# Adding the experts' rows to the output by accumulating scatters

## The diff under test

`choice_rows`, its zeroing, its load into `y12` and the function `combine` go. SyncE stores the residual `x_sb` of each batch to `out` as soon as it is there. The scatter of the expert rows goes straight to `out` with an addition in the DMA; it waits for the four stores, and from the second expert on for the landing of all scatters before it, since two experts can hold rows of the same token. As a row of `y_sb` must now be gated before it leaves, each token's row in `slot_rows` carries its batch's gate row too (260 floats instead of 132): GpSimd copies it into `routed` once a batch, and VectorE's product of expert result and slot weight becomes two instructions, one a slot tile, that multiply by that gate row as well. `slot_rows` is preset in four DMAs instead of two, and the last piece of `xs` lies in the room of `q_op`.

```diff
@@ -53,8 +53,9 @@
     SLOTS = NE * CAP
     SC = SLOTS // P
     CC = CAP // P
-    TOKEN, FIRST, W1, W2 = range(E, E + 4)
-    ROW = E + 4
+    GATE = E
+    TOKEN, FIRST, W1, W2 = range(2 * E, 2 * E + 4)
+    ROW = 2 * E + 4
     NOWHERE = 2 * N
     QT = HU * TB
     LEAD = QT + 12
@@ -77,11 +78,11 @@
 
     x_v = x.rearrange("b (t p) e -> p (b t) e", p=P)
     out_v = out.rearrange("b (t p) e -> p (b t) e", p=P)
+    out_rows_v = out.rearrange("b s e -> (b s) e")
 
     q_stack = nc.dram_tensor("q_stack", (B, QK_ROWS, H * S), BF16, kind="Internal").ap()
     k_stack = nc.dram_tensor("k_stack", (B, QK_ROWS, H * S), BF16, kind="Internal").ap()
     slot_rows = nc.dram_tensor("slot_rows", (SLOTS, ROW), F32, kind="Internal").ap()
-    choice_rows = nc.dram_tensor("choice_rows", (2 * N, E), F32, kind="Internal").ap()
 
     with ExitStack() as ctx:
         def sb(name, shape, dt=F32):
@@ -181,24 +182,21 @@
         gate_abs = qk_rest[:, 0, :, :].rearrange("p w s -> p (w s)").rearrange("p (b j e) -> p b j e", j=2, e=E)
         gate_sgn = hT[:, :, :].rearrange("p w s -> p (w s)").rearrange("p (b j e) -> p b j e", j=2, e=E)
         probs_room = room(probs[:, :, :, :], "rhs")
-        xs = probs_room[:, 0:SC * ROW].rearrange("p (k r) -> p k r", r=ROW)
+        PC = SC // PIECES
+        q_room = room(q_op[:, :, :, :], "ghs").bitcast(F32)
+        xs = [(probs_room[:, i * PC * ROW:(i + 1) * PC * ROW] if i < PIECES - 1 else q_room[:, 0:PC * ROW]
+               ).rearrange("p (k r) -> p k r", r=ROW) for i in range(PIECES)]
         part_room = room(qk_part[:, :, :, :, :], "bnws").bitcast(F32)
         WSIZE = NE * FH
         up_sb = part_room[:, 0:WSIZE].rearrange("p (n f) -> p n f", f=FH)
         gt_sb = part_room[:, WSIZE:2 * WSIZE].rearrange("p (n f) -> p n f", f=FH)
         dn_sb = part_room[:, 2 * WSIZE:3 * WSIZE].rearrange("p (n f e) -> p n f e", f=FC, e=E)
         y_sb = room(qk_rest[:, :, :, :], "iws").rearrange("p (k e) -> p k e", e=E)
-        y12 = room(qk[:, :, :, :], "bws").rearrange("p (k t e) -> p k t e", k=2, e=E)
         xn_room = room(xn[:, :, :], "te")
         gate = xn_room[:, 0:2 * FC * CAP].rearrange("p (i s) -> p i s", i=2)
         hid = xn_room[:, 2 * FC * CAP:4 * FC * CAP].rearrange("p (i f s) -> p i f s", i=2, f=FC)
-        sq_room = room(sq[:, :, :, :], "iws")
-        FILL = 4 * S
-        NCLEAR = 2 * N * E // (P * FILL)
-        zeros = sq_room[:, 0:FILL]
-        NEMPTY = 2
+        NEMPTY = 4
         empty_rows = xn_room[:, 0:SC // NEMPTY * ROW].rearrange("p (k r) -> p k r", r=ROW)
-        ysum = sq_room[:, 0:S * B].rearrange("p (b t e) -> p b t e", b=B, e=E)
         hT_room = room(hT[:, :, :], "is")
         xT = hT_room[:, 0:2 * CAP].rearrange("p (i s) -> p i s", i=2)
         second = sb("second", [P, SC])
@@ -257,7 +255,6 @@
         s_scat = [sem(f"s_scat{i}") for i in range(2)]
...
@@ -297,8 +294,7 @@
...
@@ -328,22 +324,6 @@
             _, _, t0, t1, bank = job
             return ps[:, bank, t0 * width:t1 * width]
 
-
-        POOL_SHARE = ((1, (0, TB)), (B - 1, (0, 1)))
-        DVE_SHARE = ((0, (0, TB)),) + tuple((b, (0, TB)) for b in range(2, B - 1)) + ((B - 1, (1, TB)),)
-
-        def combine(eng, ops, n, b, t0, t1):
-
-
-            tiles = slice(b * TB + t0, b * TB + t1)
-            step = ysum_ok if ops is nc.vector else ysum_pool
-            y = ysum[:, b, t0:t1, :]
-            eng.wait_ge(s_y[b], 32)
-            ops.tensor_tensor(y, y12[:, 0, tiles, :], y12[:, 1, tiles, :], ALU.add).then_inc(step, 1)
-            eng.wait_ge(step, 2 * n + 1)
-            ops.tensor_tensor(y, y, mod_row[:, b, 3:4, :].broadcast_to([P, t1 - t0, E]), ALU.mult).then_inc(step, 1)
-            eng.wait_ge(step, 2 * n + 2)
-            ops.tensor_tensor(y, y, x_sb[:, tiles, :], ALU.add).then_inc(fin_ok[b], t1 - t0)
 
         block = ctx.enter_context(nc.Block())
 
@@ -396,6 +376,11 @@
                         h0 = g * HU + i * HS
                         sp.dma_start(op[i * SIDE:i * SIDE + QK_ROWS, g, :, :].rearrange("p j s -> p (j s)"),
                                      stack[b, :, h0 * S:(h0 + HS) * S]).then_inc(s_load[g], 16)
+
+            def store_x1(b, n):
+
+                sp.wait_ge(x1_ok, n)
+                sp.dma_start(out_v[:, b * TB:(b + 1) * TB, :], x_sb[:, b * TB:(b + 1) * TB, :]).then_inc(s_out[b], 16)
 
             def load_max(b, g, i):
 
@@ -433,13 +418,12 @@
                         load_max(b + 1, 0, 0)
                     if (b, g) == (0, 1):
 
-                        sp.wait_ge(empty_ok, 2)
+                        sp.wait_ge(empty_ok, 1)
                         er = slot_rows.rearrange("(a p k) r -> a p k r", a=NEMPTY, p=P)
                         for a in range(NEMPTY):
                             sp.dma_start(er[a], empty_rows[:, :, :]).then_inc(s_clear, 16)
-                        zr = choice_rows.rearrange("(a p r) e -> a p (r e)", p=P, r=FILL // E)
-                        for a in range(NCLEAR):
-                            sp.dma_start(zr[a], zeros).then_inc(s_clear, 16)
+                    if g == 2 and b > 0:
+                        store_x1(b - 1, b)
                     if b < B - 1:
                         if g == 0:
                             store(b + 1)
@@ -452,23 +436,16 @@
                                       (dn_sb, w_out.rearrange("n (f p) e -> p n f e", p=P)))[g - 1]
                             sp.dma_start(to, of).then_inc(s_ew, 16)
 
+            store_x1(B - 1, B + 1)
             for i in range(2):
                 sp.wait_ge(s_scat[i], B // 2 * (16 * 2 * TB))
             for i in range(PIECES):
-                chunks = slice(i * EP * CC, (i + 1) * EP * CC)
-                sp.dma_start(xs[:, chunks, :], slot_rows.rearrange("(k p) r -> p k r", p=P)[:, chunks, :]
+                chunks = slice(i * PC, (i + 1) * PC)
+                sp.dma_start(xs[i][:, :, :], slot_rows.rearrange("(k p) r -> p k r", p=P)[:, chunks, :]
                              ).then_inc(s_xs[i], 16)
-            sp.wait_ge(s_back, 16 * SC)
-            cr = choice_rows.rearrange("(k t p) e -> p k t e", k=2, p=P)
-            for b in range(B):
-                for k in range(2):
-                    sp.dma_start(y12[:, k, b * TB:(b + 1) * TB, :], cr[:, k, b * TB:(b + 1) * TB, :]
-                                 ).then_inc(s_y[b], 16)
-            for b in range(B):
-                sp.wait_ge(fin_ok[b], TB)
-                sp.dma_start(out_v[:, b * TB:(b + 1) * TB, :], ysum[:, b, :, :]).then_inc(s_out[b], 16)
             for b in range(B):
                 sp.wait_ge(s_out[b], 16)
+            sp.wait_ge(s_back, 16 * SC)
 
 
         @block.gpsimd
@@ -522,7 +499,6 @@
 
             pool.wait_ge(ht_mm, B)
             pool.wait_ge(var_mm, B)
-            nc.gpsimd.memset(zeros, 0.0).then_inc(empty_ok, 1)
             link(nc.gpsimd.memset(empty_rows[:, :, :], 0.0))
             nc.gpsimd.memset(empty_rows[:, :, TOKEN:TOKEN + 1], float(NOWHERE)).then_inc(empty_ok, 1)
 
@@ -579,6 +555,8 @@
                     pool.wait_ge(token_ok, b - 1)
                     nc.gpsimd.tensor_scalar_add(routed[:, i, :, TOKEN], routed[:, i, :, TOKEN], float(2 * S)
                                                 ).then_inc(token_ok, 1)
+                nc.gpsimd.tensor_copy(routed[:, i, :, GATE:GATE + E],
+                                      mod_row[:, b, 3:4, :].broadcast_to([P, TB, E])).then_inc(gate_row_ok, 1)
 
             def rows(job):
 
@@ -595,6 +573,7 @@
             def scatter(job):
                 b, n, t0, t1, _ = job
                 pool.wait_ge(h2_ok, n + 1)
+                pool.wait_ge(gate_row_ok, b + 1)
                 pool.wait_ge(token_ok, max(1, b))
                 pool.wait_ge(w2_ok, n + 1)
                 pool.wait_ge(dest_ok, n + 1)
@@ -606,7 +585,7 @@
                             in_=routed[:, b % 2, t, :], in_offset=None,
                             bounds_check=SLOTS - 1, oob_is_err=False).then_inc(s_scat[b % 2], 16)
 
-            pool.wait_ge(s_clear, 16 * (NEMPTY + NCLEAR))
+            pool.wait_ge(s_clear, 16 * NEMPTY)
             for b in range(1, B + 1):
                 if b < B:
                     for g in range(G):
@@ -620,15 +599,18 @@
                     for job in jobs:
                         step(job)
 
+            for b in range(B):
+                pool.wait_ge(s_out[b], 16)
             for e in range(NE):
                 pool.wait_ge(slotw_ok, e // EP + 1)
                 pool.wait_ge(dn_ok, e + 1)
+                if e > 0:
+                    pool.wait_ge(s_back, 16 * CC * e)
                 for k in range(e * CC, (e + 1) * CC):
                     nc.gpsimd.indirect_dma_start(
-                        out=choice_rows, out_offset=bass.IndirectOffsetOnAxis(ap=back[:, k:k + 1], axis=0),
-                        in_=y_sb[:, k, :], in_offset=None, bounds_check=2 * N - 1, oob_is_err=False).then_inc(s_back, 16)
-            for n, (b, tiles) in enumerate(POOL_SHARE):
```

(29 more changed lines are left out.)

## The program it belongs to

```python
x = x + ga * attention(layernorm(x) * (1 + ca) + sa)
h = layernorm(x) * (1 + cb) + sb
...
out = jnp.zeros((N + 1, D))                    # N = B * S = 2048 tokens, D = 128
for e in range(N_EXPERTS):                     # 8 experts, at most 256 tokens of each
    tok, slot = jnp.nonzero(top_ids == e, size=CAPACITY, fill_value=(N, 0))
    w = probs_pad[tok, slot][:, None]
    xin = x_pad[tok]
    a, b = xin @ W[e], xin @ V[e]
    y = a * (b * jax.nn.sigmoid(b)) @ W_out[e]
    out = out.at[tok].add(y * w)
x = x + gb * out[:N]
```

## Where the time went without the edit

| | |
|---|---|
| device time, median of 3 runs | 336.58 us (335.15 to 343.7) |
| profiled execution, its own time | 334.79 us |
| its span in the trace | 332.8 us |
| TensorE busy | 276.0 us (83%) |
| VectorE busy | 238.7 us (72%) |
| ScalarE busy | 182.3 us (55%) |
| GpSimd busy | 134.4 us (40%) |
| mean granted TensorE clock | 0.92 |
| scatters into `choice_rows` (GpSimd) | 16, 15.5 us busy |

### Profiler output for the unedited kernel

One profiled execution on the slowest core, in us unless ns is written; L12 is line 12 of the kernel. 1 busy time (PEld: TensorE's weight loads), 2 busy tenths in 40 slices (PEclk: granted clock), 3 DMA queues, 4 the chain that ended last, 5 costly groups with the idle time before them and its releaser, 6 DMA issues.

```text
span 332.8 us, 5178 instructions
## 1 busy us (share of the span) xinstructions
PE 276.0 (83%) x1622; PEld 112.0 (34%) x1622; DVE 238.7 (72%) x632; ACT 182.3 (55%) x355; POOL 134.4 (40%) x157
## 2 busy tenths in 40 slices
PE   6767979989998998989898999899898988999200
PEld 6332312212221221312131222122222887899100
DVE  5888897899988569898879978988923570254125
ACT  2534536768776367866767956767888230232000
POOL 6229459990009203106401302800405766056634
PEclk9798995999998589999999979999999979999855
DMA  7255000657101611010271514510000000401193
GB/s 205 77 167 184 2 1 0 216 211 281 56 21 53 203 47 41 16 53 28 82 226 44 178 37 154 147 68 1 0 4 8 17 4 14 130 33 46 44 269 109
DMA packets 30026, 28.93 MB, mean 87 GB/s; under 512 B 4975, under 2 KB 24878, under 8 KB 29744
## 3 DMA queue, kind: packets, MB, share of 16 engines
q1 hardware_dynamic: 27792, 26.16, 24.7%
q0 software_dynamic: 1536, 2.05, 1.8%
q10 hardware_dynamic: 672, 0.40, 0.4%
HBM read 15.12 MB, written 14.52 MB: 89 GB/s over the span
## 4 chain that ended last, share of the span: by engine, by line
PE 49%; DVE 24%; issue 8%; ACT 6%; DMA 5%; POOL 5%; SPq 1%; POOLq 0%; ACTq 0%; DVEq 0%
PE ps L1357 14%; DVE neg_max L905 12%; PE ps L1345 11%; PE ps L1330 9%; ACT probs L753 4%; POOL choice_rows L627 4%; DVE xn L840 2%; PE ps L1270 2%; DMA qk<-choice_rows 2%; PE ps L1369 2%; PE ps L1301 2%; PE ps L1291 1%; POOL slot_rows L604 1%; DVE max_pair L915 1%; PE ps L1383 1%
## 5 line engine op out<-in xcount | busy, mean ns | idle before, releaser
L905 DVE TENSOR_REDUCE neg_max<-ps 128x1 f32<-128x512 f32 x256 | 161.5, 682 | 14.0 <-PE ps L1330 13.7
L753 ACT ACTIVATE probs<-ps 128x512 f32<-128x512 f32 x256 | 138.6, 599 | 52.7 <-PE ps L1345 51.7
L1330 PE MATMUL ps<-k_op,q_op 54*128 54x512 bf16 x256 | 86.3, 404 | 16.8 <-DVE neg_max L905 14.7
L1345 PE MATMUL ps<-q_op,k_op 56*128 56x512 bf16 x256 | 88.5, 399 | 2.2 <-DMA q_op<-max_part 2.0
L1357 PE MATMUL ps<-probs,v_op 128*32 128x512 f32 x512 | 72.3, 638 | 3.3 <-ACT probs L753 3.3
L604 POOL DMA_INDIRECT slot_rows<-routed,dest x32 | 31.7, 990 | 57.7 <-DVE dest L1074 49.1
L1345 PEld LDWEIGHTS ps<-q_op,k_op 56*128 56x128 bf16 x256 | 20.1, 95 | 67.1 <-ACT probs L753 51.7
L1330 PEld LDWEIGHTS ps<-k_op,q_op 54*128 54x128 bf16 x256 | 19.2, 94 | 58.4 <-DVE neg_max L905 53.5
L1301 PE MATMUL ps<-ident 128*128 128x128 f32 x191 | 26.7, 304 | 3.1 <-POOL ident L478 1.6
L1301 PEld LDWEIGHTS ps<-ident 128*128 128x128 f32 x191 | 25.0, 159 | 4.1 <-issue 2.6
L569 POOL TENSOR_SCALAR minus_mean<-mv 128x4 f32<-128x4 f32 (+1 forms) x5 | 1.2, 241 | 55.5 <-DVE var_eps L963 55.4
(11 more groups left out here) (171 smaller groups left out, 311.6 us busy)
## 6 DMA issues: line engine op xcount, KB each, us to landing
q_op<-q_stack SPq DMA_DIRECT2D x32, 108.0 KB
k_op<-k_stack SPq DMA_DIRECT2D x32, 108.0 KB
choice_rows<-sq SPq DMA_DIRECT2D x2, 1024.0 KB, 7.0
qk<-choice_rows SPq DMA_DIRECT2D x8, 256.0 KB, 4.3
q_stack<-qk_part SPq DMA_DIRECT2D x4, 384.0 KB, 2.5
k_stack<-qk_part SPq DMA_DIRECT2D x4, 384.0 KB, 2.6
slot_rows<-xn SPq DMA_DIRECT2D x2, 528.0 KB, 3.2
probs<-slot_rows SPq DMA_DIRECT2D x4, 264.0 KB, 3.7
```

The costliest lines, as they stand in the source:

```text
L753: nc.scalar.activation(probs[:, t % 2, h, :], ps[:, key_bank(n)[0], :], ACT.Exp).then_inc(exp_ok, 1)
L905: nc.vector.tensor_reduce(out=neg_max[:, n // QT % 2, col:col + 1], in_=ps[:, query_bank(n), :], axis=AX.X, op=ALU.max, negate=True).then_ ...
L1330: mm(ps[:, query_bank(n), :], q_op[rows, u % G, h % HS, t * P:(t + 1) * P], k_op[rows, u % G, h % HS, :], start=True, stop=True).then_inc( ...
L1345: mm(ps[:, bank, :], k_op[rows, g, h % HS, t * P:(t + 1) * P], q_op[rows, g, h % HS, :], start=True, stop=True).then_inc(key_mm, 1)
```

## Forecast, written ahead of the run

The ordered chain of expert scatters after attention was to set the end: a span 3.7 us shorter, plus 4 us for the additions, less 1 us at most for the clearing and memset. Forecast 335 us, range 328 to 345.

## Timing with the edit

The kernel now needs 3.6% more time.

The changed kernel takes 346.85 us (median of 5 runs, 345.2 to 352.72) against 336.58 before (median of 5, 333.16 to 343.7): a ratio of 1.0357, 95% interval 1.0251 to 1.0464. It is slower, and outside the forecast range of 328 to 345 us. Executions that fell in a slower state, at a lower granted clock, are left out of every ratio and interval here, but not out of the medians.

A forecast was written before the change was run, and what follows sets the result against it.

The forecast's parts named there:

- the 17 us of reload, sum and store: After the last expert scatter's landing at 315.82 us: reload, sums and stores up to 332.8, all 17.0 us to go.
- the chain: Expert scatters after attention: each pair lands before the next starts, a 4.4 us period that sets the end, 34.3 us in all.
- the price of the addition: Scatters into the output: adding must read the output's row first, estimated at 0.5 us for each expert, 4 us in all.
- The prediction's way to the slower side: Expert scatters: the addition takes 2 us more per expert, in issue or landing; 12 us more, about 348 us; slower chance 0.25.
- the end: After the last expert scatter's landing: 0.6 us to the end of the span at 329.1 us.
- the stage ahead: Ahead of the first expert scatter: longer slot rows and the split VectorE product delay its start by 1.3 us, to 294.2.
- the clearing and the memset that go: Off the chain: clearing of choice_rows, two transfers of 7.0 us, and GpSimd's memset go; 1 us at most taken off.

## Review

### Why the prediction was wrong

**The main cause.** Sixteen scatters that add to the output, in eight pairs of which each must have landed before the next starts, take 5.93 us a pair, and the 17 us of reload, sum and store that they replace are not enough to pay for it. In a traced execution of 343.86 us the scatters took 46.6 us from the first start to the last landing, against 22.9 for the sixteen plain ones of before. These 23.7 us more and 2.5 us from the last landing to the end, less the 17.0 replaced, are 9.2 of the 9.3 us between the spans of 332.8 and 342.1 us. With the addition alone taken out and all waits kept the kernel took 332.7 us instead of 344.4 on the same chip, and the pair 4.39 us. With the addition kept, the order taken out and each slot's row added to an output row of its own, it took 330.0 us. Both are faster than the 336.9 us that the kernel before took there, though the first leaves out the sums and the second puts them on other rows; the addition and the order together are slower.

**What was right: the chain.** The prediction said that the end would be set by a chain of issue, landing and wake for each expert and no longer by the experts' pace, with a period of 4.4 us for plain scatters: 1.28 us between the two issues, 2.27 us to landing, 0.84 us to the next start. With plain scatters and all waits, six of the seven periods measured 4.36 to 4.41 us; one was 6.32, as one landing took 4.2 us.

**The step that failed: the price of the addition.** The prediction had no row of an accumulating scatter and allowed 0.5 us for each expert, 4 us in all, so that gain and loss would nearly cancel. Measured, the spacing of a pair's two issues rose from 1.28 to 1.84 us and the landing after the second start from 2.27 to about 3.2 us: 0.56 + 0.95, so 1.5 us for each expert. From the first scatter to the last landing it took 46.6 us instead of the 34.3 reckoned for plain scatters, which is 12.3 us more, or 8.3 beyond the allowance. The prediction's way to the slower side named this mechanism with 2 us for each expert and 348 us; the measured 346.85 lies nearer to it than to the forecast of 335. The runs show that the addition is what lengthens issue and landing; by which work inside the DMA it does so stays open.

The Trainium skill states in "DMA: Bandwidth & Descriptors", section "Rules for kernel authors", that an accumulate reads its destination and writes it later, that another write landing in between is lost, and that one should wait for the earlier DMA's semaphore. By that rule the order is part of the price of an accumulating scatter whose rows can meet those of another; no run here let two such scatters meet, so the loss of an addition is not shown by one.

**A second miss: the end.** The prediction took 0.6 us from the last landing to the end of the span and named no row for it. It was 2.5 us: the drain that closes GpSimd's queue ended 4.0 us after GpSimd's last work, and that work is now the last scatter (it ends at 337.86 us, the data land at 339.6, the drain ends at 341.9). That is 1.9 us that the sum did not have. The trace of before had it to read: there too the drain ended 4.0 us after GpSimd's last work, at 332.6 us, and later than the last store's landing at 331.9.

**What was right in size: the stage ahead.** The prediction put 1.3 us on the longer slot rows and the split VectorE product. From the first of the last slot scatters to the first expert scatter it was 22.73 us against 21.34 before, 1.4 us more, 1.1 of it ahead of the first slot's transpose, where the first load of slots took 3.92 us instead of 2.86. It took off 1 us at most for the clearing and the memset that go; the last slot scatters did come 1.3 us earlier, but two executions of one kernel differ by as much, so this gain is not shown.

Together: the terms of the prediction add up to a span of 332.1 us (332.8 - 3.7 + 4 - 1); plus 8.3 for the addition and 1.9 for the end, less 0.2 for the start of the stage, it is the 342.1 us of the trace. Taken off the 336.58 us of before, its terms give 335.9 us and its slower way 348.9, about 1 us above the 335 and 348 that it wrote; this does not change the account.

### What to carry to other kernels

A scatter that adds costs more than the sum it saves suggests: here 0.57 us more to issue for 128 rows of 512 B and 0.95 us more to land. Where its rows can meet those of an earlier one, so that it has to wait, each seam between two such pairs costs a whole issue, landing and wake, here 5.9 us from pair to pair. Count the seams before trading a reload and a sum for it: the reload pays its latency once, the ordered chain pays at every seam. And when the last instruction of a kernel moves to another engine, the end of that engine's queue is part of the sum: here 4.0 us on GpSimd.

### What the runs showed of the hardware that was not expected

- GpSimd's drain ended 4.0 us after GpSimd's last instruction in all six traces, whether that was a vector operation (328.57 to 332.6 us before) or a scatter, one that adds (337.86 to 341.9 in the changed kernel) or a plain one (330.63 to 334.6).
- The profile counts 112 packets more for a scatter of 128 rows of 512 B that adds than for a plain one, at equal bytes. With two of them in flight at a time, issued every 1.85 us, they landed after 3.4 us instead of 3.2.
- In the first trace of the changed kernel the granted TensorE clock fell to half (0.50, or 1.2 GHz, in 295 to 297 us) and the first expert's eight matmuls took 3.53 instead of 1.99 us. TensorE had idled 1.4 us ahead of the slots' first transposes; in a second execution of the same kernel it idled 1.3 us there and the clock stayed. With the order of the scatters taken out it idled 1.5 us and the clock fell too. Each fall cost about 1.5 us up to the first expert scatter.
